# Attention inputs with two buffers a stage, stores counted by part, and the maxima's rows moved by one instruction in the full attentions

### What is the reference?

```python
qkv = h @ w_qkv + b_qkv
q, k, v = jnp.split(qkv, 3, axis=-1)
q = q.reshape(B, S, H, DK)      # k and v alike
...
scores = jnp.einsum('bqhd,bkhd->bhqk', q, k) / np.sqrt(DK)
attn = jax.nn.softmax(scores, axis=-1)
o = jnp.einsum('bhqk,bkhd->bqhd', attn, v).reshape(B, S, D)
x = x + o @ w_o + b_o
```

### What was edited?

Buffers, semaphores and rows.

In `attention_inputs` the block of `h` is no longer copied, and the matmuls read `h` itself. `qk_ps`, `v_ps`, `full` and `rest` get two buffers. The loops over batches are unrolled, VectorE takes the values of block k + 1 ahead of the lower parts of block k, and each part waits only for the stores of its own part. In `attention` the second of the two fills of ones in `ks` goes from VectorE to GpSimd. In the three full attentions `turn` first puts the first 64 rows of each head pair's `qs` into `s_ps` by four bfloat16 matmuls with the identity, adds the maxima on top, and ScalarE copies all 128 rows back into `qs` by one instruction instead of three rows by each of two. The causal attention keeps the two.

```diff
-        qk_ps = ctx.enter_context(nc.psum_tensor(f"{name}_qk_ps", [128, 2, TB], F32))
-        v_ps = ctx.enter_context(nc.psum_tensor(f"{name}_v_ps", [128, TB], F32))
+        qk_ps = ctx.enter_context(nc.psum_tensor(f"{name}_qk_ps", [128, 2, 2, TB], F32))
+        v_ps = ctx.enter_context(nc.psum_tensor(f"{name}_v_ps", [128, 2, TB], F32))
...
-        hb = sb("hb", [128, TB])
-        full = sb("full", [128, 2, TB])
-        rest = sb("rest", [128, 2, TB])
+        full = sb("full", [128, 2, 2, TB])
+        rest = sb("rest", [128, 2, 2, TB])
...
         @block.gpsimd
...
+            for k in range(NTB):
+                pool.wait_ge(s.part1, k + 1)
+                if k >= 2:
+                    pool.wait_ge(s.part3, k - 1)
+                nc.gpsimd.tensor_tensor(rest[:, k % 2], full[:, k % 2], part[0][:, k % 2],
+                                        ALU.subtract).then_inc(s.rest_ready, 1)
...
         @block.tensor
...
+            for k in range(NTB):
+                tok = k * TB
+                if k >= 2:
+                    pe.wait_ge(s.full_ready, k - 1)
+                for z in range(2):
+                    mm = nc.tensor.matmul(qk_ps[:, k % 2, z, :], wqk[:, z, :], h[:, tok:tok + TB], start=True, stop=True)
+                mm.then_inc(s.qk, 1)
+                if k >= 2:
+                    pe.wait_ge(s.v_read, k - 1)
...
         @block.scalar
...
-                    act.wait_ge(s.v_read, k + 1)
-                    nc.scalar.activation(hb[:], h[:, bass.ds(b * SEQ + j * TB, TB)], ACT.Copy).then_inc(s.copied, 1)
...
+                if b:
+                    act.wait_ge(stored[0][j], b * OUT)
+                nc.scalar.activation(part[0][:, j], full[:, k % 2], ACT.Copy).then_inc(s.part1, 1)
...
         @block.vector
...
+            def lower_parts(k):
+                b, j = block_at(k)
+                dve.wait_ge(s.rest_ready, k + 1)
+                if b:
+                    dve.wait_ge(stored[1][j], b * OUT)
+                nc.vector.tensor_copy(part[1][:, j], rest[:, k % 2]).then_inc(s.part2, 1)
+                dve.wait_ge(s.part2, k + 1)
+                if b:
+                    dve.wait_ge(stored[2][j], b * OUT)
+                nc.vector.tensor_tensor(part[2][:, j], rest[:, k % 2], part[1][:, j], ALU.subtract).then_inc(s.part3, 1)
+
+            values(0)
+            for k in range(NTB):
+                if k + 1 < NTB:
+                    values(k + 1)
+                lower_parts(k)
...
     def attention(nc, name, scratch, v_all, target, w):
...
+            pool.wait_ge(s.consts, CONSTS)
+            pool.memset(ks[64 + MAXR:64 + MAXR + PARTS], 1.0).then_inc(s.ones_high, 1)
+            pool.wait_ge(s.ones_high, 1)
...
             def turn(it):
...
+                for pair in range(0 if causal else 2):
+                    for r in range(2):
+                        rows = slice(64 * r, 64 * r + ROWS)
+                        nc.tensor.matmul(s_ps[64 * r:64 * r + 64, use % 2, pair, :], ident_bf[rows, 64 * r:64 * r + 64],
+                                         qs[rows, G % 4, pair, half * TB:(half + 1) * TB], start=True, stop=False,
+                                         skip_group_check=True)
                 for j in range(4):
...
-                                              nparts[:, it % 2, j * 4 + q, :], ident_bf[:], start=True, stop=True)
+                                              nparts[:, it % 2, j * 4 + q, :], ident_bf[:], start=causal, stop=True,
+                                              skip_group_check=True)
...
             def rows(it):
...
+                if not causal:
+                    nc.scalar.activation(qs[:, G % 4, :, half * TB:(half + 1) * TB], s_ps[:, use % 2],
+                                         ACT.Copy).then_inc(s.s_read, 1)
+                    return
...
-            for r in range(2):
-                V.memset(ks[64 * r + MAXR:64 * r + MAXR + PARTS], 1.0).then_inc(s.ones, 1)
+            V.memset(ks[MAXR:MAXR + PARTS], 1.0).then_inc(s.ones, 1)
```

More of the change, by code:

```diff
@@ L713, in attention_inputs @@
         bv = sb("bv", [128, 128])
-        hb = sb("hb", [128, TB])
-        full = sb("full", [128, 2, TB])
-        rest = sb("rest", [128, 2, TB])
+        full = sb("full", [128, 2, 2, TB])
+        rest = sb("rest", [128, 2, 2, TB])
         part = [sb(f"part{n}", [128, 2, 2, TB], BF16) for n in range(PARTS)]
-        s = semaphores(nc, name, "loads ones copied qk v full_ready part1 rest_ready part2 part3 "
-                                 "v_read written0 written1")
-        written = (s.written0, s.written1)
+        s = semaphores(nc, name, "loads ones qk v full_ready part1 rest_ready part2 part3 v_read "
+                                 "stored10 stored11 stored20 stored21 stored30 stored31")
+        stored = ((s.stored10, s.stored11), (s.stored20, s.stored21), (s.stored30, s.stored31))
         loads = [(wqk[:, 0, :], w["wq"]), (wqk[:, 1, :], w["wk"]), (wv[:], w["wv"])]
@@ L728, in attention_inputs, with block_at @@
                 loads.append((bv[:], w["bv"].partition_broadcast(128)))
-        OUT = 16 * 2 * PARTS
+        OUT = 16 * 2
         block = ctx.enter_context(nc.Block())
+        def block_at(k):
+            return divmod(k, 2)
         @block.sync
         def _(sp):
-            for sem in written:
-                sp.sem_inc(sem, 1)
             with nc.allow_non_contiguous_dma("biases, one value per partition"):
@@ L738, in _ @@
                     sp.dma_start(to, source).then_inc(s.loads, 16)
[L739 to L754, removed]
+            for k in range(NTB):
+                b, j = block_at(k)
+                for n, ready in enumerate((s.part1, s.part2, s.part3)):
+                    sp.wait_ge(ready, k + 1)
+                    for z in range(2):
+                        if inter:
+                            to = scratch[z, n, b * HEADS + j * 8:b * HEADS + j * 8 + 8].rearrange(
+                                "e d (u t) -> (d u) e t", u=16)
+                            source = part[n][:, j, z, :].rearrange("p (e t) -> p e t", e=8)
+                        else:
+                            to = scratch[z, n, b * HEADS:(b + 1) * HEADS].rearrange(
+                                "e d p -> (e d) p")[:, j * TB:(j + 1) * TB]
+                            source = part[n][:, j, z, :]
+                        sp.dma_start(to, source).then_inc(stored[n][j], 16)
+            for of_part in stored:
+                for sem in of_part:
+                    sp.wait_ge(sem, OUT * BATCH)
         @block.gpsimd
@@ new lines, in _ @@
+            for k in range(NTB):
+                tok = k * TB
+                if k >= 2:
+                    pe.wait_ge(s.full_ready, k - 1)
+                for z in range(2):
+                    mm = nc.tensor.matmul(qk_ps[:, k % 2, z, :], wqk[:, z, :], h[:, tok:tok + TB], start=True, stop=True)
+                mm.then_inc(s.qk, 1)
+                if k >= 2:
+                    pe.wait_ge(s.v_read, k - 1)
+                if inter:
+                    for e in range(8):
+                        for r in range(2):
+                            mm = nc.tensor.matmul(v_ps[64 * r:64 * r + 64, k % 2, e * 64:(e + 1) * 64],
+                                                  h[:, tok + e * 64:tok + (e + 1) * 64], wv[:, r * 64:(r + 1) * 64],
+                                                  start=True, stop=True)
+                else:
+                    for q in range(4):
+                        mm = nc.tensor.matmul(v_ps[:, k % 2, q * 128:(q + 1) * 128], h[:, tok + q * 128:tok + (q + 1) * 128],
+                                              wv[:], start=True, stop=True)
+                mm.then_inc(s.v, 1)
@@ L791, in _ @@
         @block.scalar
         def _(act):
-            for sem in (s.copied, s.full_ready, s.part1):
-                act.sem_inc(sem, 1)
             act.wait_ge(s.loads, 16 * len(loads))
-            with act.Fori(0, BATCH) as b:
-                for j in range(2):
-                    k = b * 2 + j
-                    act.wait_ge(s.v_read, k + 1)
-                    nc.scalar.activation(hb[:], h[:, bass.ds(b * SEQ + j * TB, TB)], ACT.Copy).then_inc(s.copied, 1)
[L801 to L810, removed]
+            for k in range(NTB):
+                b, j = block_at(k)
+                act.wait_ge(s.qk, k + 1)
+                if k >= 2:
+                    act.wait_ge(s.rest_ready, k - 1)
+                    act.wait_ge(s.part1, k - 1)
+                for z in range(2):
+                    a = nc.scalar.activation(full[:, k % 2, z, :], qk_ps[:, k % 2, z, :], ACT.Identity,
+                                             bias=bqk[:, z:z + 1] if bias else 0.0)
+                a.then_inc(s.full_ready, 1)
+                act.wait_ge(s.full_ready, k + 1)
+                if b:
+                    act.wait_ge(stored[0][j], b * OUT)
+                nc.scalar.activation(part[0][:, j], full[:, k % 2], ACT.Copy).then_inc(s.part1, 1)
@@ L812, in _ @@
```

(34 more changed lines are left out.)

### What does the profiler show before the change?

The page is one execution under the profiler, slowest core; times in us unless marked ns, Lnnn a source line. Parts: engine busy times, 40 slices in busy tenths (PEclk is TensorE's granted clock), DMA queues, the critical chain, the costliest instruction groups (busy, mean ns, idle before and its releaser), DMA issues. The chain is left out here.

```text
span 8753.9 us, 109130 instructions
## 1 busy us (share of the span) xinstructions
PE 7379.0 (84%) x38548; PEld 3089.9 (35%) x38548; DVE 5697.6 (65%) x8970; ACT 4427.0 (51%) x5608; POOL 440.2 (5%) x889
## 2 busy tenths in 40 slices
PE   5666999898699989949979595979998799899799
PEld 4442222343422224426634242422223333343344
DVE  6765999443499954429965453669996677654755
ACT  7883777534367763343333333337774356533032
POOL 0000000000100000001100000010000111100000
PEclk7786999999899999959989797979999799999999
DMA  0001000110100001001212020230001200021633
GB/s 11 1 1 46 17 19 12 39 39 21 36 23 20 16 30 39 30 7 66 70 40 63 24 64 4 67 65 20 19 9 57 75 20 22 21 95 62 162 88 96
DMA packets 279051, 353.86 MB, mean 40 GB/s; under 512 B 116032, under 2 KB 150976, under 8 KB 277248
## 3 DMA queue, kind: packets, MB, share of 16 engines
q1 hardware_dynamic: 278544, 347.24, 13.5%
HBM read 313.52 MB, written 31.98 MB: 39 GB/s over the span
## 5 line engine op out<-in xcount | busy, mean ns | idle before, releaser
L1254 DVE TENSOR_REDUCE a_halves<-a_ring 128x1 f32<-128x512 f32 (+3 forms) x3840 | 2316.6, 656 | 290.7 <-PE a_ring L1090 189.1
L1238 ACT ACTIVATE a_prob<-a_s_ps 128x1024 f32<-128x1024 f32 (+3 forms) x1920 | 1801.5, 980 | 674.7 <-PE a_s_ps L1127 669.7
L1090 PE MATMUL a_ring<-a_ks,a_qs 51*128 51x512 bf16 (+3 forms) x3840 | 1239.5, 384 | 103.3 <-DVE a_halves L1254 57.4
L519 ACT ACTIVATE m_gated<-m_gate_ps,m_ba 128x512 f32<-128x512 f32 x896 | 615.1, 687 | 1189.7 <-PE m_gate_ps L452 1139.6
L472 PE MATMUL m_out_ps<-m_hid,m_wd 128*128 128x512 f32 x2048 | 1039.6, 596 | 0.0
L1143 PE MATMUL a_o_ps<-a_prob,v 128*9 128x512 f32 (+3 forms) x7680 | 973.2, 589 | 2.9 <-ACT a_prob L1238 1.4
L1127 PE MATMUL a_s_ps<-a_qs,a_ks 51*128 51x512 bf16 (+3 forms) x3840 | 811.5, 375 | 106.2 <-ACT a_prob L1238 77.4
L1090 PEld LDWEIGHTS a_ring<-a_ks,a_qs 51*128 51x128 bf16 x3840 | 297.8, 94 | 1089.0 <-DVE a_halves L1254 885.8
L660 DVE TENSOR_TENSOR m_hid<-m_gated,m_wide 128x512 f32<-128x512 f32 x512 | 354.6, 693 | 497.6 <-PE m_out_ps L472 488.0
L647 DVE SCALAR_TENSOR_TENSOR m_hid<-m_up_ps,m_bb,m_gated 128x512 f32<-128x512 f32 x384 | 288.2, 751 | 483.8 <-PE m_up_ps L457 403.6
L457 PE MATMUL m_up_ps<-xn,m_wb 128*128 128x512 f32 x1024 | 527.1, 596 | 24.6 <-DVE m_hid L647 24.6
(11 more groups left out here) (463 smaller groups left out, 9271.9 us busy)
## 6 DMA issues: line engine op xcount, KB each, us to landing
m_wide<-m_in_dram SPq DMA_DIRECT2D x768, 128.0 KB, 2.9
m_wide<-m_in_dram SPq DMA_DIRECT2D x256, 256.0 KB, 3.2
s_cn<-c_rows SPq DMA_DIRECT2D x64, 512.0 KB, 3.6
heads<-i_part SPq DMA_DIRECT2D x192, 128.0 KB, 1.7
a_qs<-heads SPq DMA_DIRECT2D x768, 32.0 KB
a_ks<-heads SPq DMA_DIRECT2D x768, 32.0 KB
l_vs<-l_v_rows SPq DMA_DIRECT2D x64, 256.0 KB
l_gs<-l_g_rows SPq DMA_DIRECT2D x64, 256.0 KB, 8.0
```

What stands on the lines that cost most here:

```text
L519: nc.scalar.activation(gated[0:part, u % (2 if glu else HELD), :], gate_ps[0:part, u % 2, :], ACT.Silu if glu else ACT.Relu, bias=bias).th ...
L1090: mm = nc.tensor.matmul(ring[:, (use + i) % 3, 0:keys], qs[rows, g, pair, q * 128:(q + 1) * 128], ks[rows, g, pair, kh * TB:kh * TB + keys ...
L1238: nc.scalar.activation(prob[:, step % 4, 2 * pair:2 * pair + 2, off:TB], s_ps[:, use % 2, :, off:TB], ACT.Exp, scale=SCALE).then_inc(s.s_r ...
L1254: V.reduce_max(halves[:, q // 4, j * 4 + q % 4, kh:kh + 1], ring[:, use % 3, 0:keys], AX.X).then_inc(s.ring_read, 1)
```

### How fast was the old version?

| | before |
|---|---|
| median of three runs | 8757.01 us |
| profiled execution, its own time | 8755.64 us |
| span of the profile | 8753.9 us |
| TensorE busy | 7379.0 us (84%) |
| VectorE busy | 5697.6 us (65%) |
| ScalarE busy | 4427.0 us (51%) |
| GpSimd busy | 440.2 us (5%) |
| mean granted TensorE clock | 0.913 of full speed |

### What was expected?

It took the input stage as bound by a round through all engines, with TensorE next, and VectorE and TensorE as nearly full in the loop. 64 + 16 + 20 = 100 us gave 8657 us, 8 times in 10 between 8610 and 8712.

### What happened to the run time?

Faster: a run takes 1.2% less time than it did.

| | before | after |
|---|---|---|
| median (runs) | 8756.89 us (4) | 8651.05 us (4; 8641.64 to 8657.52) |
| ratio, 95% interval | | 0.9878 [0.9866, 0.989] |
| profiled execution: its time, span | 8755.64, 8753.9 us | 8641.64, 8639.8 us |
| VectorE busy | 5697.6 us | 5690.6 us |
| ScalarE busy | 4427.0 us | 4310.1 us |

The kernel is 105.8 us faster (8756.89 - 8651.05). To see where, each attention is cut at four marks of the timeline: SyncE's issue of the load of `wv`, its first load of `qs`, the first matmul of maxima, and the last addition to the output. Between them lie the input stage, the start of the attention, and its loop.

What follows compares the result with a forecast made beforehand.

Steps and rivals of the forecast that it cites:

- 64 us in the inputs: Input stages: eight blocks at 3.5 us each gain about 16 us a call, 64 us in all.
- 16 at the start: Start of each attention: fills of ones side by side gain about 4 us a call, 16 us in all.
- 20 in the loop: Loop of the full attentions: 0.2 us net a half, 20 us over 96 halves.
- with two buffers the blocks overlap: Input stage: second buffers let blocks overlap, giving 3.5 us a block where stores came 5.8 us a block.
- a round through the engines: Input stage before: bound by a round through all engines, not one; stores spread over 46.76 us.
- TensorE is next: Input stage: once blocks overlap, TensorE limits; 33.61 us at mean clock 0.74, some 25 at full clock.
- 25 us of TensorE work: Input stage: TensorE's 33.61 us falls to some 25 if denser work earns the full clock.
- The transfers, 0.33 busy now, would allow it: Input stage: transfers, 0.33 busy, leave room for the gain of about 16 us a call.
- the loads as the last wait: Start: with fills side by side, only loads of `qs` and `ks` remain to wait for; about 4 us a call.
- four identity matmuls would cost 0.5 us and leave 0.2 us a half: Loop's turn: matmuls add perhaps 0.5 us, only VectorE's second gap (0.45 us) closes; 0.2 us net a half.
- The feared way to a slower kernel: Loop: added matmuls run one by one, maxima 1 us later a half, plus 96 us; about 8817 us; slower 0.03.
- Contention between GpSimd and VectorE: Inputs, in the slower case: contention leaves a gain of only 5 us a call; about 8817 us; slower 0.03.

### Why was the prediction right in its sum and wrong in its terms?

The measured outcome, 8756.89 to 8651.05 us, has two causes of about equal weight and a smaller third. In the 96 halves of the full attentions (a half is four heads' work on 512 queries), ScalarE's one copy instead of two, less what the added matmuls cost, gave 47.7 us. In the four input stages, matmuls that read `h` instead of a copy made by ScalarE gave about 39 of 43.6 us. Filling the ones in `ks` on two engines at once gave 21.4 us. The prediction was 8657 us with 64 us in the inputs, 16 at the start and 20 in the loop: its sum of 100 us against 105.8 measured came out by luck, because an overestimate of the inputs (64 against 43.6 us) and underestimates of the loop (20 against 47.7 us) and the start (16 against 21.4 us) nearly cancelled.

The inputs. The step that failed was "with two buffers the blocks overlap", at 3.5 us a block (from 5.8, over eight blocks, that is 18 us a call; the sum took 16). That the stage was a round through the engines was right, but the round was misread: it was ScalarE's copy of `h`, TensorE's matmuls of it, and ScalarE's copies out of PSUM, each waiting for the one before. One block before, from its copy at 762.85 us to the next at 769.32, shows it (start, length, engine, line, instruction, idle before it and its releaser):

```profile
762.85 0.61 ACT L800 ACTIVATE i_hb<-h 128x512 f32 x1
763.59 3.26 PE L776 MATMUL i_qk_ps<-i_hb,i_wqk 128*128 128x512 f32 x4 [2.15 <-ACT i_hb L800]
766.89 1.26 ACT L805 ACTIVATE i_full<-i_qk_ps,i_bqk 128x512 f32<-128x512 f32 x2 [3.43 <-PE i_qk_ps L776]
768.28 1.06 ACT L810 ACTIVATE i_part<-i_full 128x1024 bf16<-128x1024 f32 x1
769.32 0.63 ACT L800 ACTIVATE i_hb<-h 128x512 f32 x1
```

The groups of TensorE's instructions in the first call had it (line, engine, instruction, count, busy, mean ns, idle before it and its releaser), first before, then after:

```profile
L776 PE MATMUL i_qk_ps<-i_hb,i_wqk 128*128 128x512 f32 x32 | 22.6, 845 | 21.8 <-ACT i_hb L800 21.8
```

```profile
L775 PE MATMUL i_qk_ps<-h,i_wqk 128*128 128x512 f32 x32 | 17.2, 665 | 8.2 <-DMA i_bv<-in_L_ffn_b_qkv 8.2
```

TensorE idled 21.8 us for the copy; now it waits once, for the weights. With the copy put back and all second buffers kept, the stores of a call spread over 47.5 to 47.7 us in the first two calls, as much as before (46.8 and 49.3); with the copy away but the waits of a single buffer, over 37.65 us; with both changes, 36.04. So, each with the other changes in place, the second buffers are worth 4.8 us in all four calls, and the copy left out 39.0 us. A copy kept but made a block ahead was not tried. What the values taken ahead, the unrolled loops and the stores by part do alone was not tried; with the copy in place they gave, with the second buffers, 4.6 us together (250.9 to 246.4 us over four calls).

The prediction's "TensorE is next" failed too, though its 25 us of TensorE work were met: TensorE was busy 24.8 us in the first call instead of 33.6, and was done at 778 us of the trace, while VectorE went on to 791. Before, the clock granted to TensorE was 0.74 of full speed over the stage, and the four matmuls shown above took 3.26 us at 0.59, near the lower of its two levels (1.2 GHz), where those of the block before them took 1.98 us at 1.00 (2.4 GHz). After, it was 0.97 from 755.9 to 766 us and 1.00 from 766 to 780. With the copy put back the mean matmul took 849 ns again, so part of what the copy cost was slower matmuls in the round; how much of the 39.0 us that is was not separated.

The size of a block was also wrong, 4.5 us instead of 3.5. The overlap sets GpSimd's subtraction beside VectorE's cast, and in most blocks of the plain layouts the cast then takes 2.1 to 2.6 us instead of 0.69: VectorE becomes the limit, at 0.88 + about 2.3 + 1.23 us. With the subtraction moved to VectorE the cast was 0.69 us in all blocks and a block took 3.91 us. The Trainium skill, page "SBUF — State Buffer", section "Who interferes with whom", says that a cast in VectorE's two-port mode and a GpSimd instruction exclude each other, whoever starts first holding the ports for its whole length. The trace agrees: the cast begun at 772.43 us beside a subtraction that ended at 774.40 us itself ended at 774.95 us.

The interleaved layer. "The transfers, 0.33 busy now, would allow it" was read in a plain layout and carried to a layer that stores in runs of 128 bytes. There the transfers stood at 143 to 145 GB/s and the stage gained 4.8 us instead of 16; with plain stores of 1024 bytes it gained 11.1 us more. That the length of the runs is the reason fits this run, where only the stores' layout changed. The Trainium skill, page "DMA: Bandwidth & Descriptors", section "Why small descriptors are slow (HBM only)", names a fixed cost in each packet and descriptor. The two rates agree in direction.

The start. The mechanism was right, the fills side by side and the loads as the last wait; the gain was 21.4 us in four calls instead of 16. All profiles with the fills side by side show 11.4 to 11.9 us for a start, all with both on VectorE 16.95 us.

The loop. The step that failed was that four identity matmuls would cost 0.5 us and leave 0.2 us a half. They do lengthen the turn by 0.55 us (1085.00 to 1085.55), but before, TensorE stood waiting for an exponential right after the turn, 0.35 us in this row of the timeline before, and they fill that wait:

```profile
1107.74 0.39 PE L1127 MATMUL a_s_ps<-a_qs,a_ks 51*128 51x512 bf16 x2 [0.35 <-ACT a_prob L1238]
```

With the matmuls kept and ScalarE's copy again two instructions of 2.05 us, the half took 23.55 us; before it was 23.30, after 22.77. So the matmuls cost 0.25 us, and the shorter copy gives 0.78 us. It frees a buffer of the scores 1 us sooner, TensorE goes on, and VectorE's 0.45 us gap and the thinner waits between its reductions close.

The feared way to a slower kernel, the added matmuls one by one and the maxima delayed by 1 us a half, did not come: the identity matmuls of two row groups run side by side, four of 512 columns in 0.55 us, where one tile of maxima of that width takes 0.21 us (1090.53 to 1090.74 in the timeline after). Contention between GpSimd and VectorE, feared beside it, did come, and cost part of the inputs' gain rather than all of it.

### What carries over to other kernels?

Before giving a stage second buffers, follow its round by the releaser of each engine's idle time: one small copy on an engine that also drains the result can chain the others, and here second buffers elsewhere did not undo it. When overlap is won, look for what now runs at the same time and check that the instructions keep their lengths. Work added to an engine costs only what is left after the wait that it fills.

### What did the runs show of the hardware that was not expected?

- ScalarE takes as long for few partitions as for many: 1.015 us for 3 x 1024 elements, 1.018 us for 64 x 1024, 1.023 us for 128 x 1024, all from PSUM to bfloat16.
- VectorE's subtraction with two inputs in SBUF, 1.23 us alone, took 3.03 us where it met GpSimd's; GpSimd's, 2.12 us alone, took up to 3.2 us.
- Of two fills of 3 x 8192 bfloat16 elements at once, VectorE's took 6.88 us, as long as alone, and GpSimd's 6.92 us, which no run shows alone.
